# Graph attention, linear attention and experts on one core: all tiles of nodes visited from the last to the first

## What was changed

All per-tile constants (base, node, valid) are turned round, so that step T works on tile 48 - T; rows of x, of the tables and of the output are addressed by that tile. Each tile's run of slots is counted from the end (511 - slot), and the list that is fetched for a position is turned back with the same sum. `low` and `high` feed the unchanged arithmetic of shares, rings and thirds. `xnT_d` and `qT_d`, which only pass tiles between steps, keep the step's number.

```diff
-SLOTS_MAX = EP // SLOT + LISTS
+SLOTS = EP // SLOT
+SLOTS_MAX = SLOTS + LISTS
...
+    turned = np.append(np.arange(NT)[::-1], NT)
-    k[:, K_BASE:K_VALID] = P * np.arange(NT + 1)
-    k[:, K_VALID:K_CELL] = p + P * np.arange(NT) < N
+    k[:, K_BASE:K_VALID] = P * turned
+    k[:, K_VALID:K_CELL] = p + P * turned[:NT] < N
...
-    k[:, K_NODE:K_PREV] = p + P * np.arange(NT + 1)
+    k[:, K_NODE:K_PREV] = p + P * turned
...
+        def first_row(eng, T):
+            at = T * -P + (NT - 1) * P
+            return at if isinstance(T, int) else eng.snap(at)
...
-                    act.dma_start(table[l + 1][bass.ds(T * P, P), :], hrow[:, 0, :]).then_inc(row_out[l + 1][0], 16)
+                    act.dma_start(table[l + 1][rows, :], hrow[:, 0, :]).then_inc(row_out[l + 1][0], 16)
...
             def res_tile(T):
-                return res[:, bass.ds(T, 1), :].rearrange("p a c -> p (a c)")
+                at = T * -1 + (NT - 1)
+                if not isinstance(T, int):
+                    at = dve.snap(at)
+                return res[:, bass.ds(at, 1), :].rearrange("p a c -> p (a c)")
...
-            dve_v.tensor_copy(span[0:NT, 0:2], ismall[0:NT, 2:4])
+            dve_v.tensor_copy(span[0:NT, 11:13], ismall[0:NT, 2:4])
+            dve.drain()
+            dve_v.tensor_scalar(low, span[0:NT, 12:13], -1.0, float(SLOTS - 1), ALU.mult, ALU.add)
+            dve_v.tensor_scalar(high, span[0:NT, 11:12], -1.0, float(SLOTS - 1), ALU.mult, ALU.add)
...
-                dve_v.tensor_copy(list_at[:, j:j + 1], small[:, 6:7]).then_inc(at_written, 1)
+                dve_v.tensor_scalar(list_at[:, j:j + 1], small[:, 6:7], -1.0, float(2 * SLOTS - 1), ALU.mult, ALU.add)
+                dve.drain()
+                dve_v.tensor_scalar(list_at[:, j:j + 1], list_at[:, j:j + 1], SLOTS - 1, None, ALU.bitwise_and).then_inc(at_written, 1)
```

More of the change, by code:

```diff
@@ L301, in first_store @@
             def first_store(T, b):
+                rows = bass.ds(first_row(sp, T), P)
                 sp.wait_ge(xT_ready, T + 1)
@@ L306, in first_store @@
                 sp.wait_ge(hp_free[0], T + 3)
-                sp.dma_start(table[0][bass.ds(T * P, P), :], hrow[:, b, :]).then_inc(row_out[0][b], 16)
+                sp.dma_start(table[0][rows, :], hrow[:, b, :]).then_inc(row_out[0][b], 16)
             first_store(0, 0)
@@ L532, in store_tile @@
             def store_tile(T):
+                rows = bass.ds(first_row(act, T), P)
                 act.wait_ge(f_acc, T + 1)
                 act.wait_ge(f_out, 16 * (T + 2))
-                act.dma_start(out[bass.ds(T * P, P), :], yacc[:, bass.ds(T % 2, 1), :].rearrange("p a c -> p (a c)")
+                act.dma_start(out[rows, :], yacc[:, bass.ds(T % 2, 1), :].rearrange("p a c -> p (a c)")
                               ).then_inc(f_out, 16)
@@ L790, in _ @@
             dve_v.tensor_scalar(ismall[0:NT, 6:8], ismall[0:NT, 6:8], 16, None, ALU.logical_shift_right)
-            dve_v.tensor_scalar(out_ctl[:, 0:1], low, float(SLOT), None, ALU.mult)
+            dve_v.tensor_scalar(out_ctl[:, 0:1], span[0:NT, 11:12], float(SLOT), None, ALU.mult)
             dve_v.scalar_tensor_tensor(out_ctl[:, 1:2], ring, 1.0, share, ALU.add, ALU.add)
@@ L834, in _ @@
             dve_v.memset(small[0:NT, 1:2], 1.0)
-            dve_v.tensor_copy(slot_of, node[:, 0:1])
+            dve_v.tensor_copy(slot_of, node[:, NT - 1:NT])
             dve.drain()
@@ L900, in first @@
             def first(T, b):
+                rows = res_tile(T)
                 dve.wait_ge(xn_free, T + 1)
-                dve_v.tensor_scalar(xn[:, b, :], res_tile(T), mv[:, bass.ds(T, 1), 0:1].rearrange("p a b -> p (a b)"),
+                dve_v.tensor_scalar(xn[:, b, :], rows, mv[:, bass.ds(T, 1), 0:1].rearrange("p a b -> p (a b)"),
                                     rstd[:, bass.ds(T, 1)], ALU.subtract, ALU.mult).then_inc(xn_ready, 1)
@@ L922, in normalise @@
                 dve.drain()
-                dve_v.tensor_scalar(xn[:, 1, :], res_tile(T), bag[:, 0, 0:1], deviate, ALU.subtract, ALU.mult).then_inc(f_xn, 1)
+                dve_v.tensor_scalar(xn[:, 1, :], rows, bag[:, 0, 0:1], deviate, ALU.subtract, ALU.mult).then_inc(f_xn, 1)
             def largest_two(T):
@@ L955, in gather_expert @@
             def gather_expert(T, e):
+                added_to = res_tile(T) if e == 0 else out_tile(T)
                 dve.wait_ge(f_y, EXPERTS * T + e + 1)
@@ L960, in gather_expert @@
                 dve_v.scalar_tensor_tensor(out_tile(T), y_psum[e % 2][:, 0:C], rt[:, R_W + e:R_W + e + 1],
-                                           res_tile(T) if e == 0 else out_tile(T), ALU.mult, ALU.add).then_inc(f_yd, 1)
+                                           added_to, ALU.mult, ALU.add).then_inc(f_yd, 1)
                 dve.drain()
@@ L1164, in activate @@
                     else:
-                        dve_v.tensor_tensor(res_tile(T), res_tile(T), xo, ALU.add)
+                        rows = res_tile(T)
+                        dve_v.tensor_tensor(rows, rows, xo, ALU.add)
                         dve.drain()
-                        dve_v.bn_stats(bst[:, 0, :], res_tile(T))
+                        dve_v.bn_stats(bst[:, 0, :], rows)
                         dve.drain()
@@ L1224, in attended @@
                 def attended(T):
+                    rows = res_tile(T)
                     dve.wait_ge(o_psum, T + 1)
-                    dve_v.tensor_tensor(res_tile(T), res_tile(T), bank[6][:, 0:C], ALU.add).then_inc(o_free, 1)
+                    dve_v.tensor_tensor(rows, rows, bank[6][:, 0:C], ALU.add).then_inc(o_free, 1)
                 def tile(T, previous):
```

## What the kernel has to compute

```python
xn = layernorm(x)                         # x: 6250 nodes x 256
# three layers of graph attention over 200000 edges, sorted by dst:
#   src uniform, dst = int(6250 * u**2), so low nodes have far more edges
for i in range(3):
    h  = (g @ W[i]).reshape(N, 8, 32)     # g = xn in the first layer
    e  = leaky_relu(el[src] + er[dst], 0.2)
    ex = exp(e - segment_max(e, dst)[dst])
    a  = ex / segment_sum(ex, dst)[dst]
    g  = segment_sum(h[src] * a, dst) + b[i]   # leaky_relu(0.01) after layers 0 and 1
x = x + g + linear_attention(xn)          # 8 heads, elu + 1 features, summed over all nodes
x = x + mixture(layernorm(x))             # router, best 2 of 8 experts, 256 -> 512 -> 256
```

## The kernel as it stood

| What | Before |
| --- | --- |
| time, median of 3 runs | 9458.21 us (9446.23 to 9465.07) |
| span of the profiled execution | 9455.6 us |
| PE busy | 6144.4 us (65%) |
| VectorE busy | 4611.0 us (49%) |
| GpSimd busy | 4509.0 us (48%) |
| ScalarE busy | 1586.2 us (17%) |
| moved by DMA | 916.19 MB, mean 97 GB/s |

### One profiled run, no edit

One profiled execution on the slowest core, in us unless ns is written; L12 is line 12 of the kernel. 1 busy time (PEld: TensorE's weight loads), 2 busy tenths in 40 slices (PEclk: granted clock), 3 DMA queues, 4 the chain that ended last, 5 costly groups with the idle time before them and its releaser, 6 DMA issues.

```text
span 9455.6 us, 145971 instructions
## 1 busy us (share of the span) xinstructions
PE 6144.4 (65%) x35030; PEld 4782.0 (51%) x35031; DVE 4611.0 (49%) x11211; ACT 1586.2 (17%) x4669; POOL 4509.0 (48%) x4739
## 2 busy tenths in 40 slices
PE   4555656666666455555555555555677788889999
PEld 3344444444444333434444444333556677777888
DVE  5444444444454444444444444445555555555554
ACT  2000000000001000000000000000123334444555
POOL 2555555445444555555554444465544444443332
PEclk8666777777777767767777777767889999999999
DMA  5333333333333333333333333333333322222221
GB/s 195 107 107 105 107 102 101 95 101 104 100 101 96 98 106 107 101 99 101 98 97 97 92 90 92 83 113 111 99 95 92 95 85 82 77 77 75 74 71 45
DMA packets 386097, 916.19 MB, mean 97 GB/s; under 512 B 130561, under 2 KB 192777, under 8 KB 385930
## 3 DMA queue, kind: packets, MB, share of 16 engines
q0 software_dynamic: 227904, 681.63, 26.3%
q1 hardware_dynamic: 115530, 194.09, 6.4%
q10 hardware_dynamic: 42624, 40.02, 1.3%
HBM read 871.89 MB, written 43.49 MB: 97 GB/s over the span
## 4 chain that ended last, share of the span: by engine, by line
PE 36%; another core or an unknown queue 22%; issue 18%; DVE 11%; DVEq 10%; ACT 2%; ACTq 1%; DMA 1%; POOL 0%; SPq 0%; POOLq 0%
PE bank L1465 22%; PE bank L1390 6%; PE bank L1379 5%; DVEq L255 3%; DVE sel L1141 3%; DVE selT L1102 2%; DVE lg L1121 1%; PE bank L1433 1%; DVEq L1141 1%; DVEq L1121 1%; ACT region L513 1%; DVE msg L1131 1%; ACT L513 1%; DVEq L1201 1%
## 5 line engine op out<-in xcount | busy, mean ns | idle before, releaser
L423 POOL DMA_INDIRECT gat<-table,meta x4716 | 4495.6, 953 | 4797.2 <-DVE sel L1141 1596.8
L1465 PE MATMUL bank<-msg,sel 128*128 x10560 | 3714.7, 506 | 1943.1 <-DVE sel L1141 1164.0
L1465 PEld LDWEIGHTS bank<-msg,sel 128*128 128x128 f32 x10560 | 2454.3, 247 | 2589.1 <-issue 2132.6
L1131 DVE SCALAR_TENSOR_TENSOR msg<-bank,gat 128x1056 f32 x1320 | 1657.9, 1256 | 355.1 <-ACT bank L556 213.9
L1141 DVE TENSOR_TENSOR sel<-iota_t,meta 128x256 f32<-128x256 f32 x2640 | 1043.3, 421 | 1337.6 <-remote 823.6
L556 ACT ACTIVATE bank<-lg 128x32 f32<-128x32 f32 x1320 | 263.1, 199 | 6417.1 <-DVE lg L1125 5385.2
L1433 PE MATMUL bank<-uvb,selT 128*128 (+1 forms) x10584 | 432.2, 173 | 969.2 <-DVE selT L1102 718.4
L1433 PEld LDWEIGHTS bank<-uvb,selT 128*128 128x128 bf16 x10584 | 408.3, 101 | 1263.1 <-DVE selT L1102 707.4
L1121 DVE TENSOR_TENSOR lg<-gat,bank 128x64 f32<-128x64 f32 x880 | 193.8, 220 | 1407.1 <-remote 1097.1
L1379 PE MATMUL bank<-xT,w 128*128 128x128 f32 x6272 | 796.3, 282 | 55.5 <-issue 55.3
L1390 PE MATMUL bank<-w,region 128*128 128x256 f32 x3136 | 787.2, 394 | 65.7 <-ACT region L513 31.6
(11 more groups left out here) (215 smaller groups left out, 2618.0 us busy)
## 6 DMA issues: line engine op xcount, KB each, us to landing
dstb<-dst_lists SPq DMA_DIRECT2D x297, 512.0 KB
gat<-table,meta POOLq DMA_INDIRECT x4716
table<-hrow ACTq DMA_DIRECT2D x98, 140.0 KB
w<-in_W SPq DMA_DIRECT2D x2, 4096.0 KB
table<-hrow SPq DMA_DIRECT2D x49, 140.0 KB, 1.7
region<-xnT_d ACTq DMA_DIRECT2D x50, 128.0 KB
region<-qT_d ACTq DMA_DIRECT2D x50, 128.0 KB
res<-in_x SPq DMA_DIRECT2D x1, 6272.0 KB, 25.3
```

What stands on the lines that cost most here:

```text
L423: pool.indirect_dma_start(gat[:, r, c, :], None, table[l], bass.IndirectOffsetOnAxis(meta[:, m, c, 0:1].bitcast(U32), 0)).then_inc(s_done, 16)
L1131: dve_v.scalar_tensor_tensor(msg[:, bass.ds(n % 2, 1), :, :].rearrange("p a c (h d) -> p (a c) h d", h=H), ex_p.unsqueeze(3).to_broadcast( ...
L1465: last = pe.matmul(acc[:, 0:MSG], sel[:, c, :], msg[:, bass.ds(m % 2, 1), c, :].rearrange("p a m -> p (a m)"), start=opens and c == 0, sto ...
```

## On the chip

The kernel needs nearly the same time, 0.43% less.

The change takes 9415.17 us (median of 7 runs, 9396.17 to 9433.84); the kernel before, in the same series, 9458.01 us (9437.62 to 9465.07). The ratio is 0.9957, 95% interval 0.9945 to 0.9969: 43 us faster by the medians. The profiled execution of after spans 9416.3 us, 39.3 us less than that of before.

What follows compares the result with a forecast made beforehand. The prediction took the chain of steps that every slot goes through as the bound. From 9458 us it took 20 for slots and 6 for experts, and added 8 for the clock and 3 for addresses: 9443 us, range 9410 to 9475.

Steps and rivals of the forecast that it cites:

- One slot less per layer saves 20 us: In each of three layers, 439 instead of 440 slots are processed with 393 lists kept; at 6.7 us each, -20 us.
- No engine is full in the first two layers, so the order should not matter there: First two layers: big and small tiles both run at 15 slots per 100 us, so tile order changes nothing.
- Two experts move to big tiles, 6 us: Last layer: two trailing experts move from five-slot tiles, 10 us each, to the two big tiles, about 7 us each: -6 us.
- TensorE is nearly full at the end of the last layer, and small tiles carry more work: Last layer's end: 12 slots per 100 us (8.3 us each) with TensorE nearly full; small tiles carry far more per-tile work.
- The clock has to climb before the last two experts, 8 us: Tail: the last two experts, alone for 62 us, now follow a big tile at clock 0.71; +8 us while it climbs.
- Address arithmetic, 3 us: Extra address arithmetic of the changed code was put at +3 us.
- The way to a slower result: Clock stays at 0.71 through the tail (87 us) and the slot isn't saved: 9480 us; slower by over 0.2% had chance 0.17.

## Afterwards

### Why the prediction came out in its range, and which of its steps failed

The forecast was 9443 us, 15 us less than before, with 9410 to 9475 as the range; 9415 us was measured, 43 us less. The side was right and the time is inside the range, but the sum behind it was not the one that happened. The side came from 20 us for saved slots, which the runs do not show; without that term the same sum gives 9463 us, slower than before. That it came out on the right side was luck.

**The main cause is the order of the tiles itself, and it has two parts of about a quarter of a per cent each (some 24 us).** (Upwards is from tile 0, with 57 slots, to tile 48, with five; downwards is the reverse.) One is which tile ends a layer: upwards with only the biggest tile moved to the end gave 0.9974 of the time before. The other is the direction of the other tiles: downwards with the smallest tile still at the end gave 0.9972. Both together, in three downward kernels that end in a big tile, gave 0.9945 to 0.9957. Upward kernels that end in the smallest tile stayed at 0.9996 to 1.0003, with one slot less, with every list moved one place in the batches of four in which lists are loaded, and with all of the new code. The second part is less cleanly cut than the first: the downward kernel that ends in the smallest tile has the two biggest tiles right before it, so some of its gain may still be due to what stands near the end of a layer. No kernel separates the two.

- *One slot less per layer saves 20 us.* The count was right (439 instead of 440 slots, 393 lists in both), the price was wrong: the upward order with 439 slots took 1.0001 of the time (0.9987 to 1.0016). The slot that goes is one for which nothing is gathered. At the end of the first layer, the messages of tile 48 took 24.6 us from first to last with six slots and 24.8 us with five, both with five lists of their own. Eight more slots a layer that each bring a list cost 6.8 us apiece. The step that failed is the mean of a rate (15 slots per 100 us) taken as the price of one slot at the end of a layer.
- *No engine is full in the first two layers, so the order should not matter there.* This failed. In three pairs of an upward and a downward trace, the first two layers together are shorter downwards each time: by 31.6 us in the change, by 15.8 us for downwards with 440 slots against upwards with 439, by 35.5 us for downwards with the smallest tile last against upwards with the lists one place later. The size is rough, as the traces of the kernel before and of the upward order with one slot less, which took the same time (ratio 1.0001), differ by some 11 us there. The last layer has no such sign: it is 9.0 and 22.8 us shorter and 13.2 us longer in the same three pairs. Equal rates over 100 us at both ends of a layer (15 slots) did not mean that the sequence is free: the rate is rounded to one slot in 15, 7%, and the effect was under 1% of a layer.
- *Two experts move to big tiles, 6 us.* No run shows this term by itself. In the trace of the change the last layer is 9.0 us shorter, which is within what single traces scatter. The last 17 messages took 127.7 us before and 96.2 us after, but these are slots of other tiles, and some 22 us of the difference are given back earlier in the layer, so the end of a layer read alone would have promised too much.
- *TensorE is nearly full at the end of the last layer, and small tiles carry more work.* The windows that the forecast named for this show messages, clock and DMA, not TensorE. Another window of before bears the first half out, with PE busy for 75 of 80 us (columns: PE, PEld, DVE, ACT and POOL busy, clock, DMA share, GB/s):

```profile
9000.00:9080.00 80.00, 75.23 (x475) 66.23 (x474) 45.91 (x127) 41.72 (x100) 33.38 (x36) 0.98 0.28 81
```

- *The clock has to climb before the last two experts, 8 us.* It cost nothing: 69.3 us from the last message to the end before, 69.2 us after. The 0.71 that the forecast took as the level to climb from is a mean over 100 us, not a level. In after the clock was at 0.74 over 20 us in which TensorE was busy for 8.93 us, and in shorter windows there it was 0.50 and 1.00 in turn; at 9336 to 9345 us, before the last message (9347.1 us), it was at 0.99, and then at 1.00 to the end. The Trainium skill says in "TensorE: Matmul & The Clock Gate", Part 1, that the throttled state is the default and that activity releases it; the trace agrees with the second half, with 0.74 over those 20 us and 1.00 over the next 10 us, in which TensorE was busy for 8.70 us. A mean of 0.74 lies between the levels of 1.2 and 2.4 GHz; it is no third one.
- *Address arithmetic, 3 us.* Nothing that can be measured: the new code counting upwards took 0.9996 of the time (0.9984 to 1.0009, so 3 us could hide in it).
- *The way to a slower result,* the clock staying at 0.71 to the end, did not happen: it was at 1.00 through the last 55 us, as before. Its other half, a slot that saves nothing, is what the runs show; and its 9480 us lay beyond the end of the range.

What stays open is how each of the two parts comes about. For the end of a layer the traces show one place, the last 17 messages of the last layer. They take 94.2 to 99.0 us in the four kernels that end in a tile of 24 or 57 slots, 127.0 to 138.4 us in the upward kernels that end in the smallest tile with five or six slots, and 117.3 us downwards with the smallest tile last. My reading is that the experts, 32 us of matmuls a tile by the page of before (796.3 and 787.2 us for 49 tiles), come more densely among the slots of small tiles:

```profile
L1379 PE MATMUL bank<-xT,w 128*128 128x128 f32 x6272 | 796.3, 282 | 55.5 <-issue 55.3
L1390 PE MATMUL bank<-w,region 128*128 128x256 f32 x3136 | 787.2, 394 | 65.7 <-ACT region L513 31.6
```

But most of the difference returns earlier in the layer, and no run takes the experts out to prove it. For the direction the traces show the first two layers as the place, and no line in them that stands out. It is not the number of slots, not the code, and not the place of the lists in their batches as far as one place further was tried. The runs of the kernel before in one series spread over up to 59 us (9320.0 to 9379.1 us, 17 runs), more than either part, so a single trace can't settle it.

### What to carry to other kernels

Where tiles differ in size and each carries a fixed piece of work for its neighbour, try ending a stage in a big tile instead of the smallest: here that alone was worth 0.26%, by moving one tile, though why is not shown. Price a unit of work by what it makes somebody wait for: a slot with a gather cost 6.8 us, one without cost nothing that could be measured at the end of a layer. For an effect of a quarter per cent, fill a square of two questions and compare ratios within a series, since single traces differ by more than that.

### What was not expected of the hardware

The same kernel took medians from 9342 to 9458 us in six series, 1.2% apart. The five series of the experiments ran on four chips, and the two series on one and the same chip agree (9342 and 9348 us), so much of this may be the chip and not the run; that is not shown. Within one series the kernel before spread over up to 59 us, and the downward kernel with 440 slots over 91 us (9364.4 to 9455.3 us, 12 runs), while the ratios of one order repeated to 0.0012. The granted clock went from 0.74 to 1.00 between neighbouring windows of 20 and 10 us, with no time lost that the end of the span would show.
